# Three output weights split inside the first attention, and zero stores and row squares spread over later sequences

**Trace summary.** How to read it: one execution, slowest core, us unless ns; L and a number is a source line. 1 busy time by engine, 2 the same in 40 slices (tenths; PEclk the granted TensorE clock), 3 DMA queues, 4 the chain that set the end, 5 groups by cost and what they waited for, 6 DMA issues and landing times. The chain is left out here.

```text
span 813.5 us, 14654 instructions
## 1 busy us (share of the span) xinstructions
PE 737.1 (91%) x4969; PEld 651.4 (80%) x4969; DVE 504.3 (62%) x1228; ACT 357.7 (44%) x680; POOL 210.7 (26%) x216
## 2 busy tenths in 40 slices
PE   5967898999999999999999999887898899999998
PEld 1747797887897888888888787776787899999865
DVE  3787757846856656766765765737644354545776
ACT  3733554454445345445445444334443444444411
POOL 1122105325314313422522512012001011260530
PEclk9988999999999999999999999899999999999989
DMA  7739727517617615815825714584356777441243
GB/s 292 261 93 327 241 52 231 171 55 223 204 36 206 199 65 155 259 60 150 242 76 148 239 61 104 127 365 159 121 184 249 277 258 257 158 122 40 72 137 117
DMA packets 77359, 138.18 MB, mean 170 GB/s; under 512 B 11729, under 2 KB 47978, under 8 KB 74354
## 3 DMA queue, kind: packets, MB, share of 16 engines
q1 hardware_dynamic: 59346, 95.18, 36.9%
q0 software_dynamic: 6096, 28.32, 10.1%
q10 hardware_dynamic: 11856, 13.90, 6.0%
HBM read 62.37 MB, written 49.82 MB: 138 GB/s over the span
## 5 line engine op out<-in xcount | busy, mean ns | idle before, releaser
L1089 PE MATMUL ps_pv<-v_rows,att 128*128 128x96 f32 x1024 | 135.8, 278 | 6.9 <-ACT att L621 6.1
L1089 PEld LDWEIGHTS ps_pv<-v_rows,att 128*128 128x128 f32 x1024 | 128.9, 197 | 9.1 <-issue 6.4
L621 ACT ACTIVATE att<-ps_a 128x512 f32<-128x512 f32 x128 | 76.3, 596 | 115.5 <-PE ps_a L1069 115.5
L852 DVE TENSOR_REDUCE rowmax<-ps_s 128x2 f32<-128x512 f32 x128 | 88.2, 690 | 62.0 <-PE ps_s L1041 60.9
L527 POOL TENSOR_TENSOR passage<-half_src,passage 128x512 fp32r<-128x512 f32 x44 | 56.6, 1292 | 168.6 <-ACT passage L627 166.1
L981 PE MATMUL ps_mm<-early,xt_or_ght 128*128 128x512 f32 x172 | 76.4, 444 | 8.5 <-DVE xs L846 2.8
L1499 DVE CAST hid_hi<-hid_f 128x256 fp32r<-128x256 f32 x118 | 35.6, 302 | 72.3 <-ACT hid_f L1427 71.4
L1069 PE MATMUL ps_a<-stacks 100*128 100x256 f32 x256 | 59.9, 316 | 11.5 <-issue 7.1
L169 POOL DMA_INDIRECT slots_scratch<-gh_tok,slot_idx x32 | 32.0, 999 | 143.3 <-DVE slot_idx L161 119.5
L982 PE MATMUL ps_mm<-early,xt_or_ght 128*128 128x512 f32 x172 | 68.7, 400 | 0.0
L983 PE MATMUL ps_mm<-early,xt_or_ght 128*128 128x512 f32 x172 | 68.7, 399 | 0.0
(11 more groups left out here) (360 smaller groups left out, 1827.8 us busy)
## 6 DMA issues: line engine op xcount, KB each, us to landing
split_scratch<-passage SPq DMA_DIRECT2D x44, 512.0 KB, 3.4
stacks<-group_T SPq DMA_DIRECT2D x256, 64.0 KB, 2.1
half_src<-in_e_w SPq DMA_DIRECT2D x40, 256.0 KB, 3.9
ring_late<-split_scratch POOLq DMA_DIRECT2D x9, 1024.0 KB, 5.5
stacks<-group_T ACTq DMA_DIRECT2D x128, 64.0 KB, 2.3
early<-split_scratch POOLq DMA_DIRECT2D x7, 1024.0 KB, 5.0
y_scratch<-gh_tok SPq DMA_DIRECT2D x5, 1280.0 KB
early<-split_scratch SPq DMA_DIRECT2D x6, 1024.0 KB, 12.7
```

The costliest lines, as they stand in the source:

```text
L621: act.activation(att[:, h % 4, :], b_a[h % 2][:], ACT.Exp).then_inc(a_exp, 1)
L852: dve.tensor_reduce(rowmax[:, (h // HG) % 2, :, h % HG], b_s[h % 2][:].rearrange("p (t k) -> p t k", t=TB), AX.X, ALU.max).then_inc(v_max, 1)
L1089: mm = pe.matmul(b_pv[:, o:o + PVW], att[:, h % 4, k * SEQ + t * P:k * SEQ + (t + 1) * P], v_rows[:, k, h * VW:h * VW + PVW], start=k == 0 ...
```

**Old kernel.**

- median of 3 runs: 818.19 us (816.86 to 819.73)
- profiled execution: its own time, span: 815.18 us, 813.5 us
- mean granted TensorE clock: 0.974
- TensorE busy: 737.1 us (91%)
- VectorE busy: 504.3 us (62%)
- ScalarE busy: 357.7 us (44%)
- GpSimd busy: 210.7 us (26%)
- DMA moved: 138.18 MB, mean 170 GB/s

**Task.**

```python
xn = _rms_norm(x, g_norm) * (1.0 + scale) + shift      # scale, shift from cond @ W_emb + b_emb
q, k, v = heads(xn @ W_qkv)                            # 16 heads of 32
q = _rms_norm(q, g_q);  k = _rms_norm(k, g_k)
attn = softmax(q @ k.T * d ** -0.5)
o = attn @ v
y = o + o @ W_out
h = y @ down_w + down_b
logits = y @ router_w + router_b - COST_LAMBDA * cost  # top 2 of 8 experts, softmax gates
out = sum over the 2 chosen e of gate * (gelu(gelu(h) @ w1[e] + b1[e]) @ w2[e] + b2[e])
out = out + 0.1 * (gelu(gelu(h) @ shared_w1 + shared_b1) @ shared_w2 + shared_b2)
x = x + (out @ up_w + up_b) + (gelu(y) @ core_w + core_b)
```

**Patch.** The output weights were split ahead of the first attention; their split, with the add of the identity to their diagonal on GpSimd, moves inside it, and the core and down weights follow behind it. The constant rows of the stacks (select_heads) are written after the second group of transposes instead of ahead of the first squares. The five stores of zeros to the scratch, 1,280 KB each, are issued one at the end of the heads of each of the sequences 1 to 5 (counted from 0) instead of at five steps of the first; their source is a row of zeros in bias_out. The row squares of the x of sequences 4 to 7 move from the last steps of the first attention to four steps of the second, and the reciprocal roots that need them to the third. The loads of that x move from step 13 to step 17 of the first.

```diff
--- before.py
+++ after.py
@@ -235,7 +235,7 @@
 
             stage = tuple(t.rearrange("p a b -> p (a b)") for t in (
                 att[:], qkraw[:, 1], resid[:, NT - 6:NT - 3, :], resid[:, NT - 3:NT, :],
-                att[:], resid[:, NT - 8:NT - 4, :], resid[:, NT - 4:NT - 1, :]))
+                resid[:, NT - 8:NT - 4, :], resid[:, NT - 4:NT, :], resid[:, NT - 8:NT - 5, :]))
             ada_row = sq[0:NB].rearrange("p a b -> p (a b)")
             junk = half_split
             emb_stage = (sq[:].rearrange("p a b -> p (a b)"), v_rows[:].rearrange("p t w -> p (t w)")[:, 0:2 * D],
@@ -294,8 +294,7 @@
             assert len(halves) == NHALF
 
             HALF_STEPS = [(10, 13)] + [(1, 3, 5, 8, 10, 13, 15)] * (NB - 2) + [()]
-            ZERO_STEPS = (0, 3, 6, 9, 12)
-            ZEROS = len(ZERO_STEPS) + 1
+            ZEROS = 5
             half_at = {}
             for b, steps in enumerate(HALF_STEPS):
                 for s in steps:
@@ -337,12 +336,13 @@
             def stage_of(n):
 
                 return stage[n]
-            W_QKV_PARTS, W_OUT_PARTS, W_CORE_PARTS, W_DOWN_PARTS = KC, KC + 1, KC + 2, KC + 3
+            W_OUT, W_CORE, W_DOWN = KC, KC + 1, KC + 2
             block = ph.enter_context(nc.Block())
 
             SMALL = 2
             ROWS = 4
             P_IDENT, P_ZEROS, P_CONSTS, P_VONES, P_EYE = 2, 3, 7, 9, 9 + KC
+            P_ZERO_ROWS = P_EYE + 1
             E_CONDT, E_ADA, E_ADAT = 1, 1 + KC, 2 + KC
             V_CONDT, V_AFFINE, V_GAINS = 1, 2, 3
 
@@ -365,7 +365,7 @@
                     src, _, size = parts[n]
                     if n >= KC:
 
-                        sp.wait_ge(v_wsplit.sem, (1, 3, 4)[n - KC])
+                        sp.wait_ge(v_wsplit.sem, (3, 4, 5)[n - KC])
                     dst = stage_of(n)[:, 0:size]
                     if len(src.shape) == 3:
                         dst = dst.rearrange("p (c n) -> p c n", c=KC)
@@ -386,11 +386,10 @@
                     load_part(n)
                 load_rows()
                 load_x(1)
-                load_part(4)
                 load_x(2)
                 load_x(3)
-                load_part(5)
-                load_part(6)
+                load_part(W_OUT)
+                load_part(W_CORE)
 
                 def load_half(u):
                     if u >= 2:
@@ -424,10 +423,11 @@
 
                 def fill_zeros(i):
 
-                    n = (MAXT + 1) * ST // P // len(ZERO_STEPS)
-                    assert n * P * len(ZERO_STEPS) == (MAXT + 1) * ST
+                    n = (MAXT + 1) * ST // P // ZEROS
+                    assert n * P * ZEROS == (MAXT + 1) * ST
+                    sp.wait_ge(p_const, P_ZERO_ROWS)
                     sp.dma_start(y_dram.rearrange("(n p) d -> p n d", p=P)[:, i * n:(i + 1) * n, :],
-                                 gh_tok[:, 0, :].unsqueeze(1).to_broadcast([P, n, L])).then_inc(d_yzero, 16)
+                                 bias_out[:, 1, 0:L].unsqueeze(1).to_broadcast([P, n, L])).then_inc(d_yzero, 16)
 
                 def fill_zero_rows():
                     sp.dma_start(slots_dram.rearrange("(e r) d -> e r d", r=REGION)[:, 0, :], gh_tok[0:E, 0, :]).then_inc(d_yzero, 16)
@@ -446,9 +446,11 @@
                         if b == 0 and s == 0:
                             sp.wait_ge(p_const, P_ZEROS)
                             fill_zero_rows()
-                        if b == 0 and s in ZERO_STEPS:
-                            fill_zeros(ZERO_STEPS.index(s))
-                        if b == 0 and s == HEADS - 3:
+                        if b == 0 and s == 10:
+                            load_part(W_DOWN)
+                        if 1 <= b <= ZEROS and s == HEADS + 1:
+                            fill_zeros(b - 1)
+                        if b == 0 and s == HEADS + 1:
                             sp.wait_ge(v_wsplit.sem, NPART)
                             for later in range(4, NB):
                                 load_x(later)
@@ -465,7 +467,7 @@
                             build_stack(b + 1, h)
                     store_ght(b)
                 sp.wait_ge(d_ght, 16 * NB)
-                sp.wait_ge(d_yzero, 16 * ZEROS)
+                sp.wait_ge(d_yzero, 16 * (1 + ZEROS))
 
 
             @block.gpsimd
@@ -496,15 +498,11 @@
                         pool.wait_ge(d_bias, 32)
                         pool.tensor_tensor(bias_out[:, 0, :], bias_out[:, 0, :], bias_out[:, 1, :], ALU.add).then_inc(p_bias, 1)
                         pool.wait_ge(p_bias, 1)
+                        pool.memset(bias_out[:, 1, :], 0.0).then_inc(p_const, 1)
                     if n < TB:
                         pool.wait_ge(v_xs, TB * (b + 1))
                         pool.wait_ge(a_ssx, TB * (b + 1))
                         bias(b * TB + n)
-
-                pool.wait_ge(d_w[W_QKV_PARTS % KC], 16 * (W_QKV_PARTS // KC + 1))
-                for c in range(KC):
-                    diagonal = stage_of(W_QKV_PARTS)[:, c * D + c * P:c * D + (c + 1) * P]
-                    pool.tensor_tensor(diagonal, diagonal, ident[:], ALU.add).then_inc(p_const, 1)
 
                 g_b = gqk[:].unsqueeze(1).to_broadcast([P, HEADS, DH])
 
@@ -529,6 +527,10 @@
 
                 for n in range(4):
                     chunk(0, n)
+                pool.wait_ge(d_w[W_OUT % KC], 16 * (W_OUT // KC + 1))
+                for c in range(KC):
+                    diagonal = stage_of(W_OUT)[:, c * D + c * P:c * D + (c + 1) * P]
+                    pool.tensor_tensor(diagonal, diagonal, ident[:], ALU.add).then_inc(p_const, 1)
                 for b in range(NB):
                     for s in range(HEADS + LAG):
                         if s < HEADS and s % HG == HG - 1:
@@ -552,12 +554,15 @@
                         act.activation(junk[:, i % 2, :], resid[:, i, :], ACT.Square,
                                        accum_out=ssx[:, i:i + 1]).then_inc(a_ssx, 1)
 
-                def split_hi(n):
+                def split_hi(n, i=0, pieces=1):
                     act.wait_ge(d_w[n % KC], 16 * (n // KC + 1))
-                    if n == W_QKV_PARTS:
+                    if n == W_OUT:
                         act.wait_ge(p_const, P_EYE)
                     _, (hi, _), size = parts[n]
-                    a_wsplit.inc(act.activation(hi, stage_of(n)[:, 0:size], ACT.Copy))
+                    at = slice(i * size // pieces, (i + 1) * size // pieces)
+                    ins = act.activation(hi[:, at], stage_of(n)[:, at], ACT.Copy)
+                    if i == pieces - 1:
+                        a_wsplit.inc(ins)
 
                 def x_affine(b):
 
@@ -633,15 +638,12 @@
                 split_hi(1)
                 act.wait_ge(v_ada, V_AFFINE)
                 x_affine(0)
-                for n in range(2, W_QKV_PARTS):
+                for n in range(2, KC):
                     split_hi(n)
                 row_squares(1)
                 row_squares(2)
-                split_hi(W_QKV_PARTS)
-                select_heads(0)
-                row_squares(3)
-
-                act.wait_ge(v_wsplit.sem, W_QKV_PARTS)
+
+                act.wait_ge(v_wsplit.sem, KC)
                 for n in range(4):
                     squares(n)
                 for n in range(4):
@@ -655,6 +657,7 @@
                 for h in range(HG):
                     build_high(0, h)
                 T_hi(0, 1)
+                select_heads(0)
 
                 for b in range(NB):
                     for s in range(HEADS + LAG):
@@ -662,16 +665,19 @@
                             copy_chunk(b + 1, s // HG)
                         if s == 1 and b >= 1:
                             select_heads(b)
+                        if b == 0 and s == 0:
+                            split_hi(W_OUT)
                         if b == 0 and s == 3:
                             for h in range(HG, 2 * HG):
                                 build_high(0, h)
-                            split_hi(W_OUT_PARTS)
-                        if b == 0 and s == 8:
-                            split_hi(W_CORE_PARTS)
-                        if b == 0 and HEADS + 2 <= s:
-                            row_squares(s - HEADS + 2)
-                        if b == 0 and s == LAG:
-                            act.wait_ge(v_wsplit.sem, W_OUT_PARTS)
+                            row_squares(3)
+                        if b == 0 and s in (7, 9):
+                            split_hi(W_CORE, (s - 7) // 2, 2)
+                        if b == 0 and s == 14:
+                            split_hi(W_DOWN)
+                        if b == 1 and s in (7, 9, 11, 12):
+                            act.wait_ge(d_ght, 16)
+                            row_squares(4 + (7, 9, 11, 12).index(s))
                         if s >= LAG:
                             exp(b, s - LAG)
                         if s in T_STEPS:
@@ -715,8 +721,8 @@
                     act.wait_ge(e_ghT, b + 1)
                     if b >= 1:
                         act.wait_ge(d_ght, 16 * b)
-                    else:
```

(22 more changed lines are left out.)

**Forecast.** The prediction took TensorE to bound this phase wherever it is fed, so the gain is TensorE idle time removed in the first 100 us. It summed 4 + 6.5 + 1 - 1 = 10.5 us to 807.5 us, between 802.5 and 813.

**After the run.** The edit saved 0.84% of the run time.

The changed kernel takes 812.17 us (median of 18 runs, 806.92 to 817.96), beside 819.70 us for the kernel before (18 runs, 816.86 to 824.42). The ratio is 0.9916, with a 95% interval of 0.9892 to 0.9941: 7.5 us faster. The forecast was 807.5 us, between 802.5 and 813, and 10.5 us off the median known then. The measured time lies 0.8 us inside the upper bound.

The account below looks back on a forecast made before the run.

Parts of the forecast that it names:

- The stores' term: First attention: without the zero stores the 4.52 us wait for a stack's DMA and most of the slow clock vanish, 6.5 us.
- The head's term: Ahead of the first attention: squares, copies, norms and transposes come about 4.5 us earlier, shortening TensorE's wait; 4 us left.
- about 1 us back: Squares in the second attention and added weight splits in the first take back about 1 us of the gain.
- The tail's term: End of the first attention: the squares leaving it give about 1 us.
- where the DMA share was 0.01: New places of the zero stores: they land at this DMA share, so they should cost nothing.
- The way to the other side: First attention: loaded ScalarE delays copies and stacks, squares delay the second; gains lost and some 4 us more, 822 us; slower 0.05.

**Why the prediction was right in direction and range, and one price too low.**

**The main cause.** The change is 7.5 us faster (ratio 0.9916, 0.9892 to 0.9941) mainly because the five stores of zeros, 1,280 KB each, left the first attention (their source changed with their place, from one row of zeros to another; the two were not run apart). Moved alone they gave a ratio of 0.9938 (0.9894 to 0.9982); everything else with the stores left in place gave 0.999 (0.9958 to 1.0022). While they ran, a 64 KB piece of a stack took 5.7 us to land on ScalarE's queue instead of 2.1; TensorE waited 4.52 us for one, and then ran partly at 1.2 GHz. From 67 to 77 us the granted clock (the last figure but two) was 0.66 before and 1.00 after:

```profile
67.00:77.00 10.00, 7.52 (x35) 6.95 (x36) 4.89 (x10) 1.57 (x3) 1.29 (x1) 0.66 0.94 305
```

```profile
67.00:77.00 10.00, 8.29 (x60) 7.24 (x58) 9.80 (x18) 4.99 (x8) 5.63 (x4) 1.00 0.82 250
```

**The stores' term (6.5 us) was nearly right.** It was summed from that wait and from the slow clock behind it. Moved alone, the stores brought the first product with the output weights from 103.29 to 97.54 us, 5.75 us; put back into the changed kernel, they made the stretch from the first to the fourteenth transposed scores 5.85 us longer (28.40 to 34.25 us).

**The head's term (4 us) was nearly right for the head.** The output weights' split and the constant rows of the stacks stood ahead of ScalarE's squares though the products were done. Without them the first scores came 3.90 us earlier in the profiled run (51.24 to 47.34 us). TensorE's first product for the queries, keys and values, ahead of all this, happened to start 0.37 us earlier in that run; from that product to the first scores it is 30.77 us before, and 27.13 to 27.29 us in the five traces with these two gone, so the change itself gave 3.5 us.

**The step that failed is the price of the moved work, "about 1 us back" for the squares and the added splits.** The moved work cost some 3 us, in three places. First, ScalarE's constant rows, now between the transposes and the copies, held up the first transposed scores: 8.89 us behind the first scores instead of 7.50. Written ahead of the squares, where ScalarE stood idle for 3.88 us, they cost nothing (7.49 us). Second, VectorE's low part of the output weights inside the attention costs 0.85 us between the first and the fourteenth transposed scores (28.40 us with it, 27.55 without). Third, the reciprocal roots of the later rows, moved from the second sequence to the third, made the third 1.0 us longer (63.43 to 64.38 us; 0.7 to 1.2 us over the four traces that have them at these steps). A part of them met GpSimd's operations and stretched, one from 0.16 to 1.02 us, but whether that is what the sequence lost by stays open: at other steps the roots stretched more and the sequence was shorter (63.89 us). The forecast gave the constant rows at their new place and the roots in the third sequence no price; it did not look at which operation stood behind each on its own engine.

**The tail's term (1 us) was too large.** With the later squares gone, the stretch from the fourteenth transposed scores to the first product with the output weights fell from 10.65 to 10.31 us.

**The sum** is 3.90 - 1.39 + 5.50 + 0.34 = 8.35 us at the first product with the output weights, or 7.98 us without the earlier start. Less 0.95 us in the third sequence that is 7.0 to 7.4 us, beside 7.5 us measured. So close an agreement is in part luck: the measured gain is known only to between 4.8 and 8.9 us, and the sum leaves out the later differences of the two traces, most of which go with the granted clock. That the stores cost nothing in their new places was borne out as far as the spread lets one see: comparisons give between nothing and 0.3 us for a sequence, and 0.3 us for one without a store too. They did not land where the DMA share was 0.01, as forecast: in the kernel before, the place where the first of them is now issued shows 0.32 (156 to 163 us).

**The range** held with 0.8 us to spare (812.17 us, upper bound 813). Of the 4.7 us by which 807.5 was too low, 1.5 us come from the kernel before, at 819.70 us over 18 runs instead of the 818.19 us of three.

**The way to the other side** that the forecast named, ScalarE delaying the copies of the first attention, was real in kind and 1.4 us in size, beside 3.5 us that the head gained.

That the split of the output weights and the rest of the change gave no clear gain alone (0.999) has this reading: with the stores in place it was 1.15 us ahead at the first product with the output weights (102.14 against 103.29 us), or 2.1 us counted from TensorE's first product, which started late in that trace, and lost 1.18 us in the third sequence (64.61 against 63.43 us). The head's gain was real, and most of it went to the constant rows and the roots.

**What to carry to other kernels.**

A large store that nobody waits for still has a place in the schedule: look for the stage where small transfers on the path share the DMA engines with it, and issue it where the DMA share is low and TensorE waits for no transfer. When work is moved off the path of one stage, read what stands behind it on the same engine at its new place, and use the idle time that the move itself opens. Before two traces are compared by a mark, look whether they agree ahead of the first thing that was changed: here they were already 0.37 us apart, and up to 1.3 us in other pairs.

**What the runs showed of the hardware that was not expected.**

The operations of the reciprocal roots, on 128x8 elements, took 0.15 to 0.17 us alone. In all 16 cases of the seven traces in which one started inside an operation of GpSimd with 0.4 us or more of it to go, it took 0.42 to 1.22 us and ended 0.02 to 0.03 us after that operation. The Trainium skill, "SBUF — State Buffer", section "SBUF: two separate sides", calls the pair of ports that the two engines share an exclusive lock, held for a whole instruction; the rows agree, with ends so close. The page limits this to operations of VectorE in a two-port mode or with two inputs from SBUF; in which mode the one-input 128x8 operations ran, no run here shows. Not every small operation is held: VectorE's FIND_INDEX8 on 128x8 elements took 0.16 us at 200.05 us in the changed kernel, inside an operation of GpSimd from 199.29 to 200.33 us.

The mean granted clock moved from execution to execution of one kernel on one core, from 0.968 to 0.985 in the changed kernel, and the time with it: 817.96 us at 0.969, 806.92 us at 0.985. That is more than the whole gain, and two profiled executions of nearly equal span (813.5 and 813.6 us) belonged to kernels 0.84% apart. In the kernel without the low part of the output weights the clock was at 0.86 from 75 to 90 us, with TensorE busy for 12.44 of the 15 us, where the changed kernel, at 12.36 us, had 1.00; what made it fall was not found.
